# A second filling turn with an order of its own, feed-forward weights split beside the first stacks, and weighing two attention steps behind the scores

**Trace summary.** How to read it: one execution, slowest core, us unless ns; L and a number is a source line. 1 busy time by engine, 2 the same in 40 slices (tenths; PEclk the granted TensorE clock), 3 DMA queues, 4 the chain that set the end, 5 groups by cost and what they waited for, 6 DMA issues and landing times.

```text
span 2470.1 us, 36994 instructions
## 1 busy us (share of the span) xinstructions
PE 2228.2 (90%) x14784; PEld 1323.9 (54%) x14784; DVE 1403.5 (57%) x2828; ACT 988.0 (40%) x1649; POOL 350.7 (14%) x479
## 2 busy tenths in 40 slices
PE   5789999999999999999999999999999999999876
PEld 2345546464554646556464554646455464655553
DVE  4456656465565755656475665746556574655443
ACT  1425253443524435253443525344352534435231
POOL 1010021202002120110202002120200212020111
PEclk7779999999999999999999999999999999999888
DMA  5323021030201203030120202102020120300000
GB/s 150 113 57 86 10 71 44 26 80 26 89 10 45 69 21 86 10 95 19 37 69 29 86 10 71 43 28 79 24 91 10 57 57 21 86 12 10 9 9 9
DMA packets 82475, 120.72 MB, mean 49 GB/s; under 512 B 15360, under 2 KB 38080, under 8 KB 82304
## 3 DMA queue, kind: packets, MB, share of 16 engines
q1 hardware_dynamic: 80000, 109.96, 15.7%
q0 software_dynamic: 2304, 8.39, 1.0%
HBM read 75.32 MB, written 41.94 MB: 47 GB/s over the span
## 4 chain that ended last, share of the span: by engine, by line
PE 69%; DVE 17%; ACT 7%; issue 2%; SPq 2%; POOL 1%; DVEq 1%; DMA 0%; ACTq 0%; POOLq 0%
PE bank L1300 10%; PE bank L1063 7%; PE bank L1233 5%; PE acc L1181 5%; PE bank L1220 5%; PE wide L1118 4%; DVE negm L888 3%; DVE stats L840 3%; PE wide L1192 3%; PE bank L1248 3%; PE bank L1052 3%; PE wide L1164 3%; PE bank L1238 3%; PE bank L1249 2%; PE bank L1252 2%
## 5 line engine op out<-in xcount | busy, mean ns | idle before, releaser
L729 ACT ACTIVATE probs<-wide 128x1024 f32<-128x1024 f32 (+3 forms) x512 | 331.6, 702 | 258.2 <-PE wide L1169 256.7
L888 DVE TENSOR_REDUCE negm<-wide 128x2 f32<-128x768 f32 (+3 forms) x352 | 388.3, 1122 | 45.0 <-PE wide L1126 41.4
L611 POOL TENSOR_TENSOR rstd<-ve,neg_half 128x4 f32<-128x4 f32 x96 | 101.0, 1052 | 1996.3 <-DVE ve L845 1996.3
L1164 PE MATMUL wide<-q_st,k_st 50*128 50x512 f32 (+3 forms) x1024 | 205.7, 416 | 31.2 <-DVE wff_lo L993 12.0
L1181 PE MATMUL acc<-probs,v_sa 128*32 128x512 f32 (+3 forms) x2048 | 199.7, 464 | 16.1 <-DVE weighed_sb L919 16.1
L1118 PE MATMUL wide<-k_st,q_st 48*128 48x128 f32 (+3 forms) x1024 | 186.1, 416 | 20.5 <-DMA k_st<-d_k 9.4
L1052 PE MATMUL bank<-ident,xh 128*128 128x128 f32 x640 | 123.2, 302 | 75.8 <-DVE xh L856 62.5
L1164 PEld LDWEIGHTS wide<-q_st,k_st 50*128 50x128 f32 x1024 | 108.2, 187 | 116.6 <-ACT probs L729 49.5
L1118 PEld LDWEIGHTS wide<-k_st,q_st 48*128 48x128 f32 x1024 | 91.4, 201 | 133.0 <-issue 102.3
L1248 PE MATMUL bank<-wff_hi,gT_hi 128*128 128x256 f32 x512 | 149.0, 291 | 0.0
L1052 PEld LDWEIGHTS bank<-ident,xh 128*128 128x128 f32 x640 | 76.8, 146 | 129.8 <-issue 61.8
(11 more groups left out here) (164 smaller groups left out, 4163.0 us busy)
## 6 DMA issues: line engine op xcount, KB each, us to landing
q_st<-d_q SPq DMA_DIRECT2D x192, 128.0 KB, 3.3
k_st<-d_k SPq DMA_DIRECT2D x192, 128.0 KB, 3.4
d_q<-parts SPq DMA_DIRECT2D x64, 256.0 KB, 2.0
d_k<-parts SPq DMA_DIRECT2D x64, 256.0 KB, 2.0
xh<-in_x_dram SPq DMA_DIRECT2D x16, 512.0 KB, 4.2
xs<-in_x_dram SPq DMA_DIRECT2D x16, 512.0 KB, 3.9
out_dram<-gates POOLq DMA_DIRECT2D x16, 512.0 KB, 3.5
probs<-in_L_xattn_Wff_dram SPq DMA_DIRECT2D x2, 1024.0 KB, 10.6
```

The lines of the kernel that those rows point to most:

```text
L729: act.activation(probs[:, st % 2, 2 * pr:2 * pr + 2, kb * P:T], ps[:, :, 0:T - kb * P], ACT.Exp, scale=ATT_SCALE).then_inc(S["exp_done"], 1)
L888: dve.tensor_reduce(negm[:, qb, h:h + 2 * per].rearrange("p (m e) -> p e m", e=2), ps[:, :, 0:per * w].rearrange("p a (h w) -> p a h w", w ...
L1164: pe.matmul(ps[:, i, 0:T - kb * P], k_st[64 * i:64 * i + SA_KM, m, kb * P:kb * P + P], q_st[64 * i:64 * i + SA_KM, m, kb * P:T], start=Tru ...
```

**Starting point.**

| | before |
|---|---|
| time, median of 3 runs | 2472.14 us |
| the profiled execution's own time | 2471.84 us |
| its span | 2470.1 us |
| mean granted TensorE clock | 0.953 |
| TensorE busy | 2228.2 us (90%) |
| VectorE busy | 1403.5 us (57%) |
| ScalarE busy | 988.0 us (40%) |
| GpSimd busy | 350.7 us (14%) |
| TensorE busy, of the 160 us from 940 to 1100 us | 150.38 us |
| TensorE busy, of the 30 us from 30 to 60 us, from 60 to 90 us | 18.13 us, 14.44 us |

**Computes.**

```python
x = x + _self_attn(layer_norm(x, g1, b1), Wqkv, Wproj_sa, bproj_sa)
x = x + _cross_attn(layer_norm(x, g2, b2), cond, Wq_ca, Wkv_ca, Wproj_ca, bproj_ca)
h = layer_norm(x, g3, b3)
x = x + (jax.nn.gelu(h @ Wff1 + bff1, approximate=False) @ Wff2 + bff2)
...
tok = input_tokens @ W_proj + b_proj
attn = jax.nn.softmax(jnp.einsum('bnd,bsd->bns', prev_states, tok) / jnp.sqrt(jnp.float32(D)), axis=-1)
routed = jnp.einsum('bns,bsd->bnd', attn, tok)
ps_n, in_n = _ln(prev_states, g_state, beta_state), _ln(routed, g_input, beta_input)
concat = jnp.concatenate([ps_n, in_n], axis=-1)
u, r = jax.nn.sigmoid(concat @ W_u + b_u), jax.nn.sigmoid(concat @ W_r + b_r)
cand = jnp.tanh(jnp.concatenate([r * ps_n, in_n], axis=-1) @ W_n + b_n)
return _ln((1.0 - u) * prev_states + u * cand, g_out, beta_out)
```

**Patch.** The list gets a new order for the loop, and fill1 a list of its own. In it pv stands two steps behind st and ahead of the next st. The turn of the context goes to the accumulator tile and to the end of the turn before, the token features between the turn of the first norm and q, the maxima's transpose of cross-attention (negm2) one attention step later, the cross-attention scores one later too, the feed-forward's maxima in pairs. The feed-forward weights are loaded right behind the first loads, into the tile of the gates, and split in two parts, one in fill0 and one in fill1; the waits for all weights move to the end of fill1. A marker that GpSimd wrote behind each store is gone, and ScalarE waits for the store itself.

```diff
-        ff_f32 = probs[:, :, :, :].rearrange("p w f t -> p w (f t)")
...
+        ff_f32 = gates[:, :, :, :].rearrange("p (w k) f t -> p w (k f t)", w=2)
...
             steps = []
             for st in range(lo, hi):
+                if st >= 2:
+                    steps += [("A", "pv", st - 2)]
+                if st >= 2 and st % NT == 1:
+                    steps += [("A", "norm", st // NT - 1)]
                 steps += [("A", "st", st)] if st < NS else []
-                steps += [("A", "pv", st - 1)] if st else []
-                if st and st % NT == 0:
-                    steps += [("A", "norm", st // NT - 1)]
             return steps
 
         def maxes(lo, hi):
...
         ORDER = (
-            steps_of("Bproj.0 Bproj.1 Bln2_stat") + attend(0, 1) + steps_of("Fnew Ffin_stat") + attend(1, 2)
-            + steps_of("Bln2_norm BctxT") + attend(2, 4) + steps_of("Ffin_norm")
-            + steps_of("Bln2T Pload_p Bk2 Bq2 Bv2 Aload_ctx") + attend(4, 5) + steps_of("Bmax2.0")
+            steps_of("Aload_ctx Bproj.0 Bproj.1 Bln2_stat Bk2") + attend(0, 1) + steps_of("Fnew Ffin_stat") + attend(1, 2)
+            + steps_of("Bln2_norm") + attend(2, 4) + steps_of("Ffin_norm")
+            + steps_of("Bln2T Pload_p Bq2 Bv2") + attend(4, 5) + steps_of("Bmax2.0")
             + attend(5, 6) + steps_of("Bmax2.1") + attend(6, 7) + steps_of("Bmax2.2")
-            + attend(7, 8) + steps_of("Bmax2.3 Bsplit2 Pln1_stat") + attend(8, 9) + steps_of("Bnegm2 Pln1_norm")
-            + attend(9, 10) + steps_of("Bst2.0 Bst2.1 Pln1T Pq Bpv2.0 Bpv2.1 Bst2.2 Bst2.3") + attend(10, 11) + steps_of("Bnorm2.0 Bnorm2.1")
+            + attend(7, 8) + steps_of("Bmax2.3 Bsplit2") + attend(8, 9) + steps_of("Pln1_stat")
+            + attend(9, 10) + steps_of("Bnegm2 Pln1_norm") + attend(10, 11) + steps_of("Bst2.0 Bst2.1 Pln1T BtokT Pq Bpv2.0 Bpv2.1 Bst2.2 Bst2.3 Bnorm2.0 Bnorm2.1")
             + attend(11, 12) + steps_of("Bpv2.2 Bnorm2.2 Bpv2.3 Bnorm2.3")
-            + attend(12, 13) + steps_of("Pk Pstack0 BtokT") + attend(13, 14) + steps_of("Bproj2.0 Bproj2.1 Bln3_stat") + attend(14, 15) + steps_of("Bln3_norm")
-            + attend(15, 17) + steps_of("Pstack1 Pload_rest Btable_gelu Pv.0 Bln3T Pv.1 Bff1.0"))
+            + attend(12, 13) + steps_of("Pk Pprepare.0 Pstack0") + attend(13, 14) + steps_of("Bproj2.0 Bproj2.1 Bln3_stat Aprepare.1") + attend(14, 15) + steps_of("Bln3_norm")
+            + attend(15, 18) + steps_of("Pstack1 Pload_rest Btable_gelu Pv.0 Bln3T Pv.1 Bff1.0"))
         at = 0
         for f in range(1, NFF):
-            hi = at + 1
+            hi = at + 2 * (f % 2) - (f == 7)
             ORDER += steps_of(f"Bff1.{f}") + maxes(at, hi)
             at = hi
...
-        ORDER += steps_of("Bn.0 Bn.1 Abias_a Pprepare")
+        ORDER += steps_of("Bn.0 Bn.1 Abias_a Aready ActxT")
+
+        ORDERS = {"fill1": (
+            steps_of("Pload_p Aload_ctx Aload_x") + attend(0, 3) + steps_of("Pln1_stat") + attend(3, 4)
+            + steps_of("Pln1_norm") + attend(4, 6) + steps_of("Pln1T Pq") + attend(6, 7) + steps_of("Pk") + attend(7, 8)
+            + steps_of("Pstack0") + attend(8, 18) + steps_of("Pstack1 Aprepare.1 Pv.0 Pv.1") + maxes(0, NMAX)
+            + steps_of("Psplit Pnegm Abias_a Aready ActxT"))}
...
-            "ctxT": [(("ctxT", 0), ("ctxT_done", 1))],
...
+        ACC_OF["ctxT", 0] = [(("ctxT", 0), ("ctxT_done", 1))]
...
+            for k, w in enumerate((l0_wff1, l0_wff2)):
+                sp.dma_start(ff_f32[:, k].rearrange("p (f n) -> p f n", n=w.shape[1]),
+                             w.rearrange("(f p) n -> p f n", p=P)).then_inc(ff_in, 16)
...
-                for k, w in enumerate((l0_wff1, l0_wff2)):
-                    load(ff_f32[:, k].rearrange("p (f n) -> p f n", n=w.shape[1]),
...
+                    if now.phase == "fill1":
+                        pool.wait_ge(w_in, N_LOAD)
...
-                pool.wait_ge(S["y_stored"], n("y_stored", b, 16))
-                pool.tensor_tensor(mark[:, :], neg_half[:, 0:1], neg_half[:, 0:1], ALU.mult).then_inc(S["y_left"], 1)
...
-                if st == 0 and now.phase == "fill1":
-                    act.wait_ge(prepared, N_PREPARED)
...
-                if u == 0 and now.phase != "fill2":
-                    act.wait_ge(S["y_left"], n("y_left", b, 0))
+                if u == 0 and now.phase == "fill2":
+                    act.wait_ge(prepared, N_PREPARED)
+                elif u == 0:
+                    act.wait_ge(S["y_stored"], n("y_stored", b, 0))
...
-            def prepare(b, _):
-
-                if now.phase != "fill0":
+            def prepare(b, w):
+
+                hi, lo = ((wff1_hi, wff1_lo), (wff2_hi, wff2_lo))[w]
+                if now.phase != ("fill0", "fill1")[w]:
                     return
-                dve.wait_ge(w_in, N_LOAD)
-
-                dve.tensor_scalar(w_n[:, 0:NF, :], w_n[:, 0:NF, :], 0.5, None, ALU.mult).then_inc(prepared, 1)
-                for w, (hi, lo) in enumerate(((wff1_hi, wff1_lo), (wff2_hi, wff2_lo))):
-                    hi, lo = (part[:, :, :].rearrange("p f n -> p (f n)") for part in (hi, lo))
-                    dve.tensor_copy(hi, ff_f32[:, w]).then_inc(prepared, 1)
-                    dve.wait_ge(prepared, 2 * w + 2)
-                    dve.tensor_tensor(lo, ff_f32[:, w], hi.bitcast(f32), ALU.subtract).then_inc(prepared, 1)
+                dve.wait_ge(ff_in, 32)
+                hi, lo = (part[:, :, :].rearrange("p f n -> p (f n)") for part in (hi, lo))
+                dve.tensor_copy(hi, ff_f32[:, w]).then_inc(prepared, 1)
+                dve.wait_ge(prepared, 2 * w + 1)
+                dve.tensor_tensor(lo, ff_f32[:, w], hi.bitcast(f32), ALU.subtract).then_inc(prepared, 1)
+                if w:
+                    dve.wait_ge(w_in, N_LOAD)
+                    dve.tensor_scalar(w_n[:, 0:NF, :], w_n[:, 0:NF, :], 0.5, None, ALU.mult).then_inc(prepared, 1)
...
-            def prepare(b, _):
-                if now.phase == "fill0":
+            def ready(b, _):
+                if now.phase == "fill1":
                     pe.wait_ge(w_in, N_LOAD)
                     pe.wait_ge(prepared, N_PREPARED)
```

More of the change, by code:

```diff
@@ L93, in build @@
         neg_half = sb("neg_half", [P, NT])
-        mark = sb("mark", [P, 1])
         table_mark = sb("table_mark", [P, 1])
@@ L237, in build @@
                   "drain0": (B - 3, "FBA"), "drain1": (B - 2, "FB"), "drain2": (B - 1, "F")}
-        PHASES = {name: (j, [x for x in ORDER if x[0] in stages]) for name, (j, stages) in PHASES.items()}
+        PHASES = {name: (j, [x for x in ORDERS.get(name, ORDER) if x[0] in stages])
+                  for name, (j, stages) in PHASES.items()}
         BEFORE = {"fill0": [], "fill1": ["fill0"], "fill2": ["fill1"], "loop": ["fill2", "loop"],
@@ L283, in build @@
         sem("y_stored", 16)
-        sem("y_left", 1)
         BANK_OF = {
@@ L425, in build @@
         w_in = es.enter_context(nc.semaphore("w_in"))
+        ff_in = es.enter_context(nc.semaphore("ff_in"))
         prepared = es.enter_context(nc.semaphore("prepared"))
@@ L433, in build @@
         N_FIRST = 16 * (len(COLS) + 2)
-        N_LOAD = 16 * (6 + 6 + 2 * NC + 2 * 2 * HG)
+        N_LOAD = 16 * (6 + 4 + 2 * NC + 2 * 2 * HG)
         block = es.enter_context(nc.Block())
@@ L463, in load_rest @@
                     load(row[:, :], v.rearrange("(a n) -> a n", a=1).broadcast_to((P, D)))
-                for k, w in enumerate((l0_wff1, l0_wff2)):
-                    load(ff_f32[:, k].rearrange("p (f n) -> p f n", n=w.shape[1]),
-                         w.rearrange("(f p) n -> p f n", p=P))
                 for dst, w in ((wq_ca, l0_wq_ca), (w_u, l1_w_u), (w_r, l1_w_r), (w_n, l1_w_n)):
@@ L1330, in _ @@
                 "proj2": project_out("proj2", wproj_ca, att2T, "att2_done"),
-                "prepare": prepare, "ff1": hidden, "ff2": hidden_out, "route": route_scores, "routeT": route_turn,
+                "ready": ready, "ff1": hidden, "ff2": hidden_out, "route": route_scores, "routeT": route_turn,
                 "routed": route_tokens, "ra": gate("r", w_r, psnT, "psn_done", (0, 1), ends=False),
```

**Predicted.** The prediction took TensorE, busy 90% of the span, to bound the steady loop, so reordering could win only its waits. 2472 us less 28 in the loop and 9 at the start gave 2435 us, range 2415 to 2459.

**Effect.** Faster: a run takes 2.4% less time than it did.

| | before | after |
|---|---|---|
| time, median | 2470.45 us (4 runs, 2459.89 to 2473.70) | 2411.61 us (4 runs, 2408.87 to 2416.78) |
| ratio | | 0.9759, 95% interval 0.9732 to 0.9786 |
| the profiled execution's own time | 2471.84 us | 2416.78 us |
| its span | 2470.1 us | 2415.1 us |
| mean granted TensorE clock | 0.953 | 0.948 |

The kernel is 58.8 us faster by the medians; the two profiled executions differ by 55.0 us. The span can be cut at the first matmul of each batch's output projection of self-attention (L1220 before, L1228 after). By these cuts the filling of the kernel before takes its first 303 us and the draining its last 266 us, more than the 90 and 170 us given with the profile before. Stretches of the kernel before, by windows: what stands ahead of the first projection, the third filling turn, the 13 turns of the loop, and the draining.

What follows compares the result with a forecast made beforehand.

Steps and rivals of the forecast that it cites:

- Both terms of the sum: Predicted savings: 28 us net in the loop and its neighbours, and 9 us at the start.
- Four gaps of 51 us in all get other work: Per-batch TensorE waits to be filled: maxima's transpose 16.5 us, head group's first weighing 15.0, q projection 11.1, scores behind cross-attention 8.8.
- q2 loses the step between it and its copy, 11 us: At q2, a new wait for its own copy, about 0.85 us per batch, 11 us lost.
- I take 28 us as the net in the loop and its neighbours.: Loop and neighbours: 51.4 us of gaps, not all closing, less q2's 11 us and new idle time, saves 28 us.
- The start gives 9 us: Before the first scores, earlier loads and a partly deferred weight split save 9 us of a 12.0 us TensorE wait.
- The deferred half of the split falls into a wait: At the start, 3.5 us of deferred VectorE splitting falls into a wait for the second batch's stacks.
- The strongest way to the other side: Buffers held longer, 0.3 us at 16 places per batch, and early loads delaying first q: about 2480 us; slower 0.07.

**Why the change was worth more than was predicted.**

The prediction was 2435 us, range 2415 to 2459, faster with a chance of 0.88; the change measured 2411.6 us, 58.8 us faster than before instead of 37. The direction was right, and the idle time fell where it was expected, in the loop. Both terms of the sum were mis-sized, and the busy time of TensorE, a term that the sum put at nothing, fell as well.

The main cause of the measured gain is TensorE's idle time in the 13 loop turns: 120.5 us before, 83.0 after, 37.5 of the 55.0 us by which the profiled executions differ. The second cause, which the prediction had only as a possible cost, is that the row maxima now come in pairs between the feed-forward's steps. With them put back singly the kernel took 2428.6 us, 12 to 17 us more at like mean clock, while its idle time stayed the same (82.1 us). A turn at a clock of 0.98 took 146.6 us before, 142.2 with the change and 143.3 with the maxima singly, so the pairs are 1.1 of the 4.4 us.

- *Four gaps of 51 us in all get other work.* Right for three of them. The waits for the copy ahead of q, for the maxima's split and behind the cross-attention scores (11.1, 15.3 and 8.2 us in the loop) are gone, and the accumulator's fell from 14.7 to 7.5. That makes 41.8 us; other rows gave some 11 more, among them 6.3 of the norm's turn waiting for VectorE, and new waits took 15.7 back. With the weighing put back to one step behind the scores the accumulator's wait was gone altogether, so the later weighing is not what shortened it in the new order, and the wait behind the cross-attention scores was back at 8.9 us. With the token features moved back from between the first norm's turn and q, the copy's wait returned at 11.0 us and the kernel took 2425.2 us, 13.6 more. But a closed gap is not always a gain: with the transpose of the cross-attention maxima put back one step its wait returned (10.3 us), the scores' waits for the exponentials fell from 12.3 to 2.2 us, and the kernel took 2406.8 us, no more than with it moved. The other moves of the change (the context's turn, the cross-attention scores) were not put back alone.
- *q2 loses the step between it and its copy, 11 us.* This term was mis-sized: it waits 3.2 us in 13 turns. The price had been taken from q, which waits 0.85 us. With the weighing one step behind, the row does name that copy and shows 0.5 us a turn. Ahead of q, in the kernel before, ScalarE's copy stood behind a 1.03 us exponential; so a neighbour's price holds only if the other engine has the neighbour's queue too.
- *"I take 28 us as the net in the loop and its neighbours."* This is the step that failed, by its size: it counted waits alone and put the change of TensorE's busy time at nothing. Measured are 48.5 us in the loop, 2.4 in the filling turn ahead and -0.5 in the draining: 50.4. Idle time gave 37.5, busy time 11.0. In idle time the net was 10 us too small, 8 of them the wait of q2 that came out smaller; the busy time was taken as fixed. The same matmuls take less time when they change kind less often, and that stands in no wait row: it shows in the mean length, 439 ns against 454 for the first of the feed-forward's matmuls with pairs and without. The Trainium skill's page "TensorEngine Tiling (Array Packing)", section "Key Properties", says: "Mode switching requires drain". The runs fit that, since the maxima's matmuls use 48 and 64 rows and the feed-forward's 128, with an estimated 0.37 us for one change there and back; they did not separate the tiling from other differences of the two kinds, so why a change costs time is not shown.
- *The start gives 9 us.* Mis-sized too: 4.6 us. The wait for the weights' split (12.0 us) did go, and the first score starts 6.1 us earlier, held by the maxima's own transpose, copy and DMA as the prediction had said. But the work then ran at half the clock for 16.6 us instead of 7.1, and the steps up to v took 4.6 us longer. In the kernel with the weighing put back, where the half clock ended 7.3 us behind the first score, the first projection began 4 us sooner, at 148.1 us. The earlier stacks took a 3.9 us wait away, which the prediction had not priced. With the second filling turn taken from the loop's list a wait of 2.8 us returned; the kernel took 2414.6 us, 3.0 more, which is not clear of the 1 to 2 us between the chips.
- *The deferred half of the split falls into a wait.* Nearly right: the wait for the stacks had gone, and the split (121.44 to 124.87 us) ended 2 us behind the first maxima's matmul. One later matmul of the maxima then waited 2.3 us for VectorE, but all of them took 26.2 us from the first start to the last end, against 25.8 before.
- *The strongest way to the other side: later weighing and paired maxima hold the buffers longer, 0.3 us at each of 16 places.* That price is some 62 us in 13 turns, and would give about 2497 us, not the 2480 that the prediction named. The waits of scores on exponentials did grow, from 5.5 to 18.0 us in the loop, a fifth of it. They do not come from the later weighing: with it put back 15.5 us of them stand, and with the transpose of the cross-attention maxima put back they fall to 8.8. The pairs gave time instead.
- *The weighing two steps behind.* The prediction gave it no price of its own. In the old order it alone brought the kernel to 2434.3 us, 37.8 less than the kernel before beside it, of which 25 to 27 us remain when executions of like clock are compared. In the new order it brings nothing that the runs show and has a cost: with it put back to one step the kernel took 2384.1 us, 27.5 us faster than the change as made, with 85.6 us of idle time against 83.0. The difference lies in the granted clock: turns of equal clock have equal length (142.2 us at 0.98 in both), but the earlier weighing had mean clocks of 0.955 to 0.970 and the later one 0.948 to 0.951. In the old order the later weighing did not lower the clock (0.955 to 0.958, against 0.949 to 0.959 before). Why the clock differs was not found, and stays open.

**What to carry to other kernels.**

Read waits as places in the order, one by one, and look which other wait takes over when one is closed; the test is the idle time of the whole turn, not the row that vanished. When matmuls of different tile shapes alternate, count the changes: grouping them gained time here (1.1 us in a turn of 142) that no wait row shows, only the means of the matmuls. And compare variants at equal granted clock as well as by their medians: two orders with idle times within 3 us of each other differed by 27 us, and turns of equal clock did not differ, and an order that is best by its waits need not be the one that runs fastest.

**What the runs showed of the hardware.**

- The granted clock falls for short stretches in the middle of a loop in which TensorE is over 93% busy, and often at the same places of a turn. Before, it fell in 12 of the 13 loop turns some 32 to 33 us behind the projection, and in 10 of them again some 125 us behind it. With the change the first place is left in four turns only, and all 13 have a fall 117 to 121 us behind the projection; with the weighing put back the first place has none and the second seven. The first place, before, comes after two waits of 1.2 and 1.1 us close together. By windows, ahead of, in and behind one such stretch:

```profile
1798.00:1803.40 5.40, 3.11 (x42) 1.69 (x44) 4.93 (x16) 3.94 (x5) 1.03 (x1) 1.00 0.00 0
1803.40:1806.80 3.40, 3.40 (x16) 1.35 (x10) 2.23 (x6) 0.00 (x0) 0.00 (x0) 0.52 0.00 0
1806.80:1812.00 5.20, 4.35 (x21) 2.28 (x18) 0.00 (x0) 3.48 (x5) 0.00 (x0) 0.99 0.00 0
```

  TensorE was busy 3.11 of the 5.4 us ahead and 3.40 of 3.40 in it. Stretches show 1.00 or 0.50 and values between only where a stretch is cut across. The Trainium skill's page "TensorE: Matmul & The Clock Gate", section "What's actually happening", names two levels, 1.2 and 2.4 GHz. The trace agrees with it in that there are two and that one is half of the other.
- A low clock can last while the engine is 96 to 98% busy: TensorE was busy 16.0 of 16.6 us at 0.50 at the start of the changed kernel, and 32.5 of 33.2 us with the second filling turn from the loop's list.
- Like work does not get like clock: in the kernel with the weighing put back, turns of the same steps with the same waits had no fall at all six times in 13 (139.9 to 140.0 us) and one fall seven times (141.1 to 142.2 us); the traces do not explain which.
